# The first attention: two row blocks of first scores ahead of the out projection, a second bank for late out projections, logits ahead of the last sums

**Trace summary.** One profiled execution on the slowest core, in us unless ns is written; L12 is line 12 of the kernel. 1 busy time (PEld: TensorE's weight loads), 2 busy tenths in 40 slices (PEclk: granted clock), 3 DMA queues, 4 the chain that ended last, 5 costly groups with the idle time before them and its releaser, 6 DMA issues.

```text
span 314.1 us, 4352 instructions
## 1 busy us (share of the span) xinstructions
PE 254.9 (81%) x1513; PEld 192.2 (61%) x1513; DVE 230.4 (73%) x389; ACT 169.1 (54%) x335; POOL 97.5 (31%) x76
## 2 busy tenths in 40 slices
PE   6768589888689789999950348587989999999994
PEld 2355345555466458888720448585768888888882
DVE  4089666678632889877998999977676766767665
ACT  1036445533441948888614122227757777777771
POOL 5185000000000028474610422480054743753210
PEclk9556555555555999999995577799999999999999
DMA  7733000000000002210020000002002102000001
GB/s 172 239 98 103 3 0 3 2 0 2 2 0 0 2 1 67 68 48 21 0 67 0 3 1 0 0 2 67 0 0 70 37 31 67 2 0 0 3 0 68
DMA packets 3156, 9.80 MB, mean 31 GB/s; under 512 B 365, under 2 KB 365, under 8 KB 3069
## 3 DMA queue, kind: packets, MB, share of 16 engines
q1 hardware_dynamic: 3134, 9.52, 10.5%
HBM read 8.99 MB, written 0.52 MB: 30 GB/s over the span
## 4 chain that ended last, share of the span: by engine, by line
PE 59%; DVE 26%; ACT 5%; issue 5%; DMA 3%; POOL 2%; DVEq 0%; POOLq 0%; ACTq 0%
PE bank L250 58%; DVE negm L825 6%; DVE early L974 3%; DVE val L981 3%; DMA early<-in_cond_pack 3%; DVE bank L987 1%; DVE probs L1019 1%; DVE bank L1000 1%; DVE g_lo L936 1%; DVE x L930 1%; POOL w_lo L1068 1%; ACT L562 1%; ACT val L562 1%; DVE val L994 1%; POOL probs L1106 1%
## 5 line engine op out<-in xcount | busy, mean ns | idle before, releaser
L936 DVE TENSOR_TENSOR g_lo<-bank,g_hi 128x512 fp32r<-128x512 f32 x96 | 66.2, 691 | 31.3 <-ACT bank L562 29.8
L1078 POOL TENSOR_TENSOR x<-x,weighted 128x512 f32<-128x512 f32 x26 | 33.6, 1294 | 68.6 <-DVE weighted L923 54.4
L562 ACT ACTIVATE g_hi<-bank 128x512 fp32r<-128x512 f32 x64 | 38.3, 599 | 23.5 <-PE bank L250 23.5
L250 PE MATMUL bank<-g_hi,w_hi 128*128 128x512 f32 x96 | 38.2, 398 | 4.9 <-DVE g_lo L936 4.6
L250 PE MATMUL bank<-const,probs 128*128 128x128 f32 x128 | 21.4, 341 | 25.4 <-DVE probs L1019 25.4
L250 PE MATMUL bank<-mo_hi,w_hi 128*128 128x512 f32 x96 | 38.1, 397 | 0.4 <-DVE mo_lo L800 0.4
L562 ACT ACTIVATE bank<-bank 128x512 f32<-128x512 f32 x64 | 38.0, 594 | 0.0
L250 PE MATMUL bank<-mo_hi,w_lo 128*128 128x512 f32 x96 | 37.6, 392 | 0.0
L250 PE MATMUL bank<-g_hi,w_lo 128*128 128x512 f32 x96 | 37.4, 390 | 0.0
L250 PE MATMUL bank<-g_lo,w_hi 128*128 128x512 f32 x96 | 37.4, 390 | 0.0
L250 PE MATMUL bank<-mo_lo,w_hi 128*128 128x512 f32 x96 | 37.4, 390 | 0.0
(11 more groups left out here) (139 smaller groups left out, 454.4 us busy)
## 6 DMA issues: line engine op xcount, KB each, us to landing
raw<-in_w_layer SPq DMA_DIRECT2D x8, 512.0 KB, 3.7
raw<-in_w_layer SPq DMA_DIRECT2D x8, 256.0 KB, 2.8
early<-in_cond_pack SPq DMA_DIRECT2D x1, 1145.6 KB
xT<-in_x_t SPq DMA_DIRECT2D x1, 512.0 KB, 10.7
out_t<-x SPq DMA_DIRECT2D x2, 256.0 KB, 2.2
const<-in_const_pack SPq DMA_DIRECT2D x1, 469.0 KB, 11.1
projp<-in_proj_pack SPq DMA_DIRECT2D x1, 449.5 KB, 9.8
selp<-in_sel_pack SPq DMA_DIRECT2D x1, 64.0 KB, 11.1
```

The costliest lines, as they stand in the source:

```text
L250: return nc.tensor.matmul(dst, lhs, rhs, start=start, stop=stop, **kw)
L562: return nc.scalar.activation(dst, src, func, **kw)
L936: v.tensor_tensor(g_lo[:, c % 3, :], bank[1 + c % 3][:], g_hi[:, c % 3, :].bitcast(F32), ALU.subtract).then_inc(lo_done, 1)
L1078: p.tensor_tensor(x1[:, tokens], before[:, tokens], weighted[:, j % 2, :], ALU.add).then_inc(acc_done, 1)
```

**Old kernel.**

| what | value |
|---|---|
| median of 3 runs | 315.74 us |
| profiled execution, its own time | 315.88 us |
| its span in the trace | 314.1 us |
| TensorE busy | 254.9 us (81%) |
| VectorE busy | 230.4 us (73%) |
| ScalarE busy | 169.1 us (54%) |
| GpSimd busy | 97.5 us (31%) |
| chain that ended last: TensorE, VectorE, ScalarE | 59%, 26%, 5% |
| TensorE's granted clock, 30 to 100 us | 0.50 |
| TensorE's granted clock, 102 to 165 us | 1.00 |

**Reference program.**

```python
# layer 0: hs = conditional linear of x (weights made from cond_512)
Q = (hs @ q_w + q_b)          # 16 heads, the first 4 of each head's 8 columns are used
K = (hs @ k_w + k_b)          # 16 heads of 4
V = (hs @ v_w + v_b)          # 16 heads of 4
scores = einsum('bhsk,bhtk->bhst', Q[..., :KPH], K) / math.sqrt(KPH)
attn = softmax(scores, axis=-1)
ao = einsum('bhst,bhtv->bhsv', attn, V)
mla_out = ao @ o_w + o_b
probs = softmax(mla_out @ router_w + router_b, axis=-1)
topw, topi = top_k(probs, 2)
# combine: the two weights, normalised; 8 experts: gelu(mla_out @ w1 + b1) @ w2 + b2
x = x + hs + 0.3 * moe_out
# layer 1: a modulated linear, attention over the 16 heads of each token,
# a second modulated linear, router, 8 experts; added to x
```

**Patch.** In each block the first scores of row blocks 0 and 1 are issued right behind the spread of the sums, then the out projection, then row blocks 2 and 3, and only then the part or skip product. The out projections of blocks 3 to 7 go to bank 2, and the sums of blocks 5 to 7 no longer wait for ScalarE's eviction of an out projection. The logits of layer 0 go to bank 4 in place of bank 6; in block 7 four of them stand ahead of the sums, once the first two exponentials are out, and two behind the last spread and the out projection of block 6. One `keep_warm` product of four is gone, and the other three stand ahead of the logit of block 6. On VectorE `normalise` stands ahead of `split_output` in block 6, and `diagonals` has gone from block 5 to the place between the last two normalisations. The demodulation products come behind the first scores of block 0.

```diff
-LOGIT_BANK = (6, 7)
+LOGIT_BANK = (4, 7)
...
+        def mo_bank(b):
+
+            return 7 if b < PER_HALF - 1 else 2
...
-            pe.wait_ge(wsq_done, 2)
-            pe.wait_ge(style_done, 1)
-            for w in range(2):
-                m = mm(bank[0][:, 32 + 8 * w:40 + 8 * w], wsq[:, w, :], style2[:, w, :])
-            m.then_inc(demod_mm, 1)
...
             def output_projection(b):
                 pe.wait_ge(ao_done, b + 1)
                 pe.wait_ge(ld_const, 32)
-                mm(bank[7][:, 0:SEQ], C("ow"), ao[:, SEQ * b:SEQ * (b + 1)]).then_inc(mo_mm, 1)
+                if b == PER_HALF - 1:
+                    pe.wait_ge(hs_done, HALVES)
+                elif b >= PER_HALF:
+                    pe.wait_ge(mo_done, b)
+                mm(bank[mo_bank(b)][:, 0:SEQ], C("ow"), ao[:, SEQ * b:SEQ * (b + 1)]).then_inc(mo_mm, 1)
...
             for r in range(4):
                 first_scores(0, r)
+            pe.wait_ge(wsq_done, 2)
+            pe.wait_ge(style_done, 1)
+            for w in range(2):
+                m = mm(bank[0][:, 32 + 8 * w:40 + 8 * w], wsq[:, w, :], style2[:, w, :])
+            m.then_inc(demod_mm, 1)
             minus_max(0)
             part(FIRST_PARTS + 1)
             for b in range(BATCH):
...
                 if b >= 1:
                     spread_sums(b - 1)
+                if b + 1 < BATCH:
+                    first_scores(b + 1, 0)
+                    first_scores(b + 1, 1)
                 if b >= 2:
                     output_projection(b - 2)
-
+                if b + 1 < BATCH:
+                    first_scores(b + 1, 2)
+                    first_scores(b + 1, 3)
                 if b + 1 < PER_HALF:
                     part(FIRST_PARTS + 2 * b + 2)
                 elif b + 1 == PER_HALF:
                     skips(0)
-                if b + 1 < BATCH:
-                    for r in range(4):
-                        first_scores(b + 1, r)
+                elif b == BATCH - 1:
+                    pe.wait_ge(exp_done, 4 * b + 2)
+                    for t in range(4):
+                        logits(0, t)
                 if b == 0:
                     pe.wait_ge(v_done, 1)
-                if b >= 2:
+                if 2 <= b <= PER_HALF:
                     pe.wait_ge(mo_done, b - 1)
                 pe.wait_ge(exp_done, 4 * (b + 1))
...
-            for t in range(BATCH - 2):
-                logits(0, t)
             spread_sums(BATCH - 1)
             output_projection(BATCH - 2)
+            logits(0, 4)
+            logits(0, 5)
+            keep_warm(3, bank[3])
             logits(0, BATCH - 2)
-            keep_warm(4, bank[3])
             output_projection(BATCH - 1)
             keep_warm(2, bank[3])
             logits(0, BATCH - 1)
...
-                activate(mo[:, SEQ * b:SEQ * (b + 1)], bank[7][:, 0:SEQ], ACT.Identity, bias=C("ob0")).then_inc(mo_done, 1)
+                activate(mo[:, SEQ * b:SEQ * (b + 1)], bank[mo_bank(b)][:, 0:SEQ], ACT.Identity, bias=C("ob0")).then_inc(mo_done, 1)
...
+                if b >= 2:
+                    normalise(b - 2)
                 if b == BATCH - 2:
                     split_output(0, 0)
-                if b >= 2:
-                    normalise(b - 2)
                 if b < PER_HALF:
                     part_whole(FIRST_PARTS + 2 * b + 1)
                 elif b == PER_HALF:
                     skip_sum(1)
-                elif b == PER_HALF + 1:
-                    diagonals()
             dve.wait_ge(ld_const, 32)
             v.tensor_copy(sel[0:16, :], selp[:]).then_inc(sel_done, 1)
             normalise(BATCH - 2)
+            diagonals()
             normalise(BATCH - 1)
```

**Outcome.** The kernel now needs 1.3% less time.

With the change the kernel takes 312.07 us (median of 4 runs, 311.16 to 313.59); the kernel before took 316.1 us (median of 4, 312.83 to 316.91). The ratio is 0.9874, with a 95% interval of 0.9836 to 0.9913: 1.3% faster, 4.0 us. The profiled execution took 311.16 us, with a span of 309.4 us against 314.1 us.

What follows compares the result with a forecast made beforehand. The loop at 1.2 GHz was held by maxima, then TensorE's queue; the experts by TensorE. Terms 0.5 + 0.5 + 0.8 + 0.1 - 0.5 + 1.4 + 1.5 = 4.3 us saved, giving 311.3 us, range 307.0 to 315.5.

Steps and rivals of the forecast that it cites:

- the earlier maxima: Blocks 0, 1, 3, 4, 5: maxima start 0.7 us earlier; TensorE's queue then binds; gains 0.1, 0.5, 0.5, 0.4, 0.4 us.
- Block 2: Loses 0.5 us: part product comes last, its eviction (0.63 us) ahead of the output eviction the sums wait for.
- Block 6: Sums' spread waited 1.20 us for normalisation behind the split; split now last, with earlier scores, gains 1.4 us.
- The tail: Tail: four logits run before the sums, two after the spread; the last out projection comes about 1.5 us earlier.
- The clock: Clock rises only several microseconds into the experts (one warming product less, new order): about 318 us; slower: chance 0.05.

**Why the total was right and its terms mostly were not.**

**The main cause.** Two things made the kernel faster: the new order, and TensorE's clock, which rose earlier. Both show in the 13 us between block 7's second scores and the routing, where the profiled executions differ by 4.77 us; their whole spans differ by 4.7 us. The order of the tail (logits ahead of the last sums, one filler less, a bank of its own for late out projections) is worth 2.00 us: with the tail of the change alone and TensorE at 1.2 GHz all through it, that stretch took 11.06 us against 13.06 before. It took 11.06 us again in two variants of the changed kernel in which the clock rose late. The clock is worth 2.77 us: in the changed kernel the granted clock rose from 0.50 to 1.00 at 90 us in place of 101 us, and the stretch took 8.29 us.

That is the profiled execution, the fastest of the four. Of the median gain of 4.0 us the order has the larger part. At the low level it gave 0.37 us in the blocks and 2.00 us in the tail; the other 1.6 us are, by an estimate from these, the clock. The mean granted clock of whole executions fits: the four took 311.16 us at 0.833, 311.39 at 0.828, 312.75 at 0.813 and 313.59 at 0.814, and the profiled execution of the kernel before 315.88 at 0.813. With no more clock than before the change thus still gave 2.3 to 3.1 us. The mean covers other stretches too, so this is coarse. That an earlier clock alone can give such a gain is shown: with nothing but seven products on zeros in TensorE's idle times the old order took 311.7 us, 4.6 us under the kernel before, and with two of them 313.44 us, 2.3 us under.

**The predicted time.** 311.3 us, range 307.0 to 315.5; measured 312.07 us. The sum was 4.3 us (from 315.74 us that gives 311.4, a slip of 0.1), the measured gain 4.0. That it came so near is luck: the order gave 2.4 us and not 4.3, and a clock that the sum did not contain made up for nearly all of the rest.

**The term that failed: the earlier maxima.** The prediction had "two row blocks ahead of the out projection" start the maxima 0.7 us earlier, said that TensorE's own queue then binds, and counted 0.1 + 0.5 + 0.5 + 0.8 = 1.9 us for blocks 0, 1, 3, 4 and 5. By the distances between the starts of minus_max, which spreads the maxima, those blocks gained 0.40 - 0.12 + 0.02 - 0.12 + 0.06 = 0.24 us. Only block 0 gained more than 0.1 us. The first pair of maxima did start earlier, and the waits for them shrank, but two things took that back. In blocks 4 and 5 minus_max still waits, for the last of the four maxima, whose row blocks still stand behind the out projection: in block 4 it ended 4.97 us behind the second scores, before 4.86. In blocks 1 and 3 TensorE's queue does bind, as foreseen, but it was priced at its old length. In block 3 TensorE had 4.38 us of work and 0.97 us of waiting between second scores and minus_max; with the change it had 5.32 us and no wait. An out projection between the two pairs of row blocks held its queue for 0.73 us, where it had held it for 0.29 ahead of a skip product. How the rest of the growth arises was not taken apart.

**Block 2.** Predicted a loss of 0.5 us, because ScalarE evicts the part product ahead of the out projection for which the sums wait. The mechanism held: TensorE waited 0.94 us for that eviction, and the block lost 0.98 us. The term was half its size. With that product alone back in its old place the kernel took 310.3 us, and the block 6.80 us between the starts of minus_max where, at a like clock, it took 7.85 us with the product behind.

**Block 6.** Predicted 1.4 us, measured 1.12 (from 7.70 to 6.58 us between the starts of minus_max). The swap of normalisation and split carries most of it: putting it back cost 0.78 us in that block.

**The tail.** Predicted 1.5 us from the order; the order gave 2.00. The last out projection stood 11.31 us behind block 7's second scores before, 9.17 with the tail of the change alone, and 6.92 in the changed kernel: 2.14 us by the order and 2.25 by the clock.

**The clock.** The prediction named it only as a danger, a later rise with a time of 318 us. In the profiled execution it went the other way. Why it rose at 90 us there is not shown. Three kernels with this order of the loop, but for at most one product or one split, had it rise for good only at 100 us (the loop of the change alone), 96.5 us (the changed kernel with block 2's part product put back) and 96.8 us (with the split put back), and in each of them it had been up in the loop for some 3.5 us at a time: from 52 to 56 us in the first two, from 59 to 63 us in the third, and in the last two again from 66 to 69 us. Filling the idle times of the old order did bring the rise forward, from 101 us to 91.5 us with two fillers and to 87 us with seven, by one trace each; the mean clock of all runs moved the same way (0.816 without, 0.822 with two, 0.831 with seven). The Trainium skill, in "TensorE: Matmul & The Clock Gate", section "What's actually happening", says that "the default state is throttled, and activity releases the throttle", and that the moment of the change differs from run to run. The fillers agree with the first, but the profiled executions begin at a granted clock of 1.00 (0 to 8 us), and 16 us of unbroken work in the loop went by at 0.50. The second fits the four runs of the changed kernel, whose mean clock went from 0.813 to 0.833.

**What to carry to other kernels.**

When a group of results has one consumer, count the last member, not the first: here work moved ahead of half a group gained little, as the other half stayed behind the same operation. When a wait is removed and a queue binds next, price that queue in its new order: here it had grown by as much as the wait had shrunk. When TensorE stands at its low level next to a stretch that it bounds, price the clock and the order apart, by a run that changes only one, and by the granted clock of every execution and not of the profiled one alone. An engine that evicts in a fixed order, here ScalarE, makes a product that is moved late delay the eviction behind it: a move on one queue has to be followed on the next.

**What the runs showed of the hardware that was not expected.**

- The clock did not rise at full modelled load: in the changed kernel TensorE was busy for 16.00 of 16.00 us from 40 to 56 us, with many small products, and the granted clock stayed at 0.50. The busy share of the profile did not foretell the rise here.
- Once up, it can fall within the same stage: with seven fillers it was up at 87 us and back at 0.50 at 93.6 us; in three kernels with the new loop order it was up for some 3.5 us in the loop and fell again.
- The time from the routing to the end was 212.86 to 213.04 us in all eight profiled kernels, whatever the clock had done ahead of it. So none of the gain arises behind the routing, and none is lost there.
- Kernels that share their loop order differ by about a microsecond in it for each stretch of some 3.5 us in which the clock was up: block 2 took 7.85 us with it and 8.77 without, with the part product behind in both. This makes part of the spread of 2.4 us between the runs of the changed kernel plausible, as their mean granted clock says too; it was not followed run by run.
